# The last stage in tiles of 128 tokens, its weights prepared in an earlier stage, the second attention's units ordered by batch

### Which function is being tuned?

```python
# x: (2, 1024, 512); concat: heads of the second attention, put together
x = x + (concat @ Wo + bo)                      # _L1_xattn_ref, last line
lhs = _layernorm(x)
lhs_scale = max(abs(lhs), over each token's 512) / 127
rhs_scale = max(abs(rhs), over each column's 512) / 127
q_lhs = clip(round(lhs / lhs_scale), -127, 127)
q_rhs = clip(round(rhs / rhs_scale), -127, 127)
x = x + (q_lhs @ q_rhs) * lhs_scale * rhs_scale
```

### What was edited?

The two weights are loaded and prepared inside the stage of the shift rows, by a new class whose parts every engine calls behind its own work there; rhs is handed to the kernel transposed, so that its first turning falls away. The second attention takes its units batch by batch (the four groups of batch entry 0, then those of 1), and after the sixth store the attention loads the output of chunk 0 for the last stage. In the last stage, quantised tokens are float16, are turned tile by tile and multiplied tile by tile, with double or triple buffers; normalising, scaling by the inverse scale, and the eviction of the product with the token's scale are on ScalarE; one reduction with absolute value takes the place of a maximum and a minimum; the product with the column scales is a separate VectorE pass; stores go out in halves of a chunk. In the diff below, semaphore declarations and most of the removed lines are left out (they stand in the functions above).

```diff
-def shift_rows(nc, name, const, sets, first, scr, segments):
+def shift_rows(nc, name, const, sets, first, scr, segments, io=None, product=None):
...
+        if product:
+            product.buffers(s)
...
+                if product:
+                    product.vector(dve)
...
+                if product:
+                    product.tensor(pe, const["ident"][:])
...
+                if product:
+                    product.scalar(act, const["ident"][:])
...
+                if product:
+                    product.load(sp, io)
...
-def attention(nc, name, const, scr, units, slots, depth):
+def attention(nc, name, const, scr, units, slots, depth, product=None):
...
+                    if product and do is store and stores(w) == HG + 2:
+                        for k, sem in enumerate(stored):
+                            sp.wait_ge(sem, 32 * len(range(k, HG, len(stored))))
+                        product.load_first(sp, scr)
...
-def quantised_product(nc, io, scr, const, out):
+class Product:
+    def __init__(self, s):
+        self.wo = [s.sb(f"wo{n}", [P, CT, C], F16) for n in "hl"]
+        self.rq = s.sb("rq", [P, CT, C], F16)
+        self.srow = s.sb("srow", [P, C], F32)
+        self.ident16 = s.sb("ident16", [P, P], F16)
+        self.ya = [s.sb(f"ya{n}", [P, CT, CH], F16) for n in "hl"]
+    def buffers(self, s):
+        self.w32 = s.sb("w32", [P, CT, C], F32)
+        self.rt = s.sb("rt", [P, CT, C], F32)
+        self.rtq = s.sb("rtq", [P, CT, C], F16)
+        self.wide = s.sb("wide", [P, CT, P], F32)
+        self.mx, self.sc, self.inv = (s.sb(n, [P, CT], F32) for n in ("mx", "sc", "inv"))
+        self.bank = s.pb("bank", [P, CT + 1, CH])
+    def load(self, sp, io):
+        sp.dma_start(self.rt[:], rearranged_weight(io["L1_ffn_rhs"])).then_inc(self.r_loaded, 16)
+        sp.dma_start(self.w32[:], rearranged_weight(io["L1_xattn_Wo"])).then_inc(self.w_loaded, 16)
+    def load_first(self, sp, scr):
+        for part, src in zip(self.ya, ("YH", "YL")):
+            sp.dma_start(part[:], chunk_of(scr[src], 0)).then_inc(self.y_loaded, 16)
+    def vector(self, dve):
+        dve.wait_ge(self.r_loaded, 16)
+        dve.tensor_reduce(self.mx[:], self.rt[:], AX.X, ALU.max, apply_absolute_value=True).then_inc(self.rs, 1)
+        dve.tensor_scalar(self.sc[:], self.mx[:], 1e-12, 1.0 / INT8_MAX, ALU.max, ALU.mult).then_inc(self.rs, 1)
+        dve.reciprocal(self.inv[:], self.sc[:]).then_inc(self.rs, 1)
+        for j in range(CT):
+            dve.tensor_scalar(self.rt[:, j, :], self.rt[:, j, :], self.inv[:, j:j + 1], ROUND, ALU.mult, ALU.add).then_inc(self.rs, 1)
+        dve.tensor_scalar(self.rt[:], self.rt[:], ROUND + INT8_MAX, ROUND - INT8_MAX, ALU.min, ALU.max).then_inc(self.rs, 1)
+        dve.tensor_scalar(self.rtq[:], self.rt[:], -ROUND, None, ALU.add).then_inc(self.rtq_done, 1)
+        dve.tensor_copy(self.wide[:], self.sc[:].unsqueeze(2).to_broadcast([P, CT, P])).then_inc(self.wide_done, 1)
+        dve.wait_ge(self.wh_done, 1)
+        dve.scalar_tensor_tensor(out=self.wo[1][:], in0=self.w32[:], scalar=WS, in1=self.wo[0][:], op0=ALU.mult, op1=ALU.subtract).then_inc(self.wl_done, 1)
+    def tensor(self, pe, ident):
+        pe.wait_ge(self.rtq_done, 1)
+        pe.wait_ge(self.ident_done, 1)
+        for k in range(CT):
+            for j in range(CT):
+                mm = pe.matmul(self.bank[:, k, j * P:(j + 1) * P], self.rtq[:, j, k * P:(k + 1) * P], self.ident16[:], start=True, stop=True,
+                               skip_group_check=True)
+            mm.then_inc(self.turned, 1)
+        pe.wait_ge(self.wide_done, 1)
+        for j in range(CT):
+            mm = pe.matmul(self.bank[:, CT, j * P:(j + 1) * P], self.wide[:, j, :], ident, start=True, stop=True, skip_group_check=True)
+        mm.then_inc(self.turned, 1)
+    def scalar(self, act, ident):
+        act.activation(self.ident16[:], ident, ACT.Copy).then_inc(self.ident_done, 1)
+        act.wait_ge(self.w_loaded, 16)
+        act.activation(self.wo[0][:], self.w32[:], ACT.Copy, scale=WS).then_inc(self.wh_done, 1)
+        for k in range(CT):
+            act.wait_ge(self.turned, k + 1)
+            act.activation(self.rq[:, k, :], self.bank[:, k, :], ACT.Copy).then_inc(self.read, 1)
+        act.wait_ge(self.turned, CT + 1)
+        act.activation(self.srow[:], self.bank[:, CT, :], ACT.Copy).then_inc(self.read, 1)
+def quantised_product(nc, io, scr, const, pre, out):
...
+        x = s.sb("x", [P, 3, TT, C], F32)
+        xn = s.sb("xn", [P, 2, TT, C], F32)
+        xq = s.sb("xq", [P, 2, TT, C], F16)
+        xt = s.sb("xt", [P, 2, CT, P], F16)
+        res = s.sb("res", [P, 2, TT, C], F32)
+        ya = [pre.ya, [s.sb(f"ya{n}", [P, CT, CH], F16) for n in "hl"]]
+        top, inv, back = (s.sb(n, [P, TT], F32) for n in ("top", "inv", "back"))
+        scale = s.sb("scale", [P, 2, TT], F32)
+        turn = s.pb("turn", [P, 2, CT, P])
+        prod = s.pb("prod", [P, 2, CH])
...
+                def load_y(c):
+                    if c >= 2:
+                        sp.wait_ge(y_done, (c - 1) * TT)
+                    for part, src in zip(ya[c % 2], ("YH", "YL")):
+                        sp.dma_start(part[:], chunk_of(scr[src], c)).then_inc(y_loaded[c % 2], 16)
                 def load_x(c):
+                    if c >= 3:
+                        sp.wait_ge(res_done, (c - 2) * TT)
+                    sp.dma_start(x[:, c % 3], scr["X2"][c]).then_inc(x_loaded[c % 3], 16)
+                def store(c):
+                    for h in range(0, TT, HALF):
+                        sp.wait_ge(res_done, c * TT + h + HALF)
+                        sp.dma_start(out_c[c][:, h:h + HALF, :], res[:, c % 2, h:h + HALF, :]).then_inc(stored[c % 2], 16)
                 load_x(0)
                 sp.dma_start(bo[:], row_of(io["L1_xattn_bo"])).then_inc(b_loaded, 16)
-                load_next(1)
-                over_turns(turn, sp)
-                sp.wait_ge(stored, START + 16 * NX)
+                load_y(1)
+                load_x(1)
+                load_x(2)
+                load_y(2)
+                load_y(3)
+                store(0)
+                load_x(3)
+                for c in range(1, NX):
+                    store(c)
+                for sem in stored:
+                    sp.wait_ge(sem, 32 * NX // 2)
+                def project(c):
+                    if c:
+                        pe.wait_ge(y_loaded[c % 2], 32 * ((c + 1) // 2))
                     for j in range(TT):
+                        if c:
+                            pe.wait_ge(x3_done, (c - 1) * TT + j + 1)
                         t = slice(j * P, (j + 1) * P)
+                        mm = split_product(pe, proj[:, j, :], tiles(ya[c % 2][0], t), tiles(ya[c % 2][1], t), tiles(pre.wo[0]), tiles(pre.wo[1]), CT)
+                        mm.then_inc(y_done, 1)
+                def transposed(n):
+                    c, t = n // TT, n % TT
+                    pe.wait_ge(xq_done, n + 1)
+                    if n >= 2:
+                        pe.wait_ge(t_read, n - 1)
                     for k in range(CT):
+                        mm = pe.matmul(turn[:, n % 2, k, :], xq[:, c % 2, t, k * P:(k + 1) * P], pre.ident16[:], start=True, stop=True,
+                                       skip_group_check=True)
+                    mm.then_inc(t_done, 1)
+                def product(n):
+                    pe.wait_ge(t_read, n + 1)
+                    if n >= 2:
+                        pe.wait_ge(f_read, n - 1)
+                    for k in range(CT):
+                        mm = pe.matmul(prod[:, n % 2, :], xt[:, n % 2, k, :], pre.rq[:, k, :], start=k == 0, stop=k == CT - 1)
+                    mm.then_inc(f_done, 1)
+                pe.wait_ge(pre.wl_done, 1)
+                pe.wait_ge(pre.read, CT + 1)
+                pe.wait_ge(pre.y_loaded, 32)
+                project(0)
+                project(1)
+                for i in range(NX):
+                    if i + 2 < NX:
+                        project(i + 2)
+                    for t in range(TT):
+                        transposed(i * TT + t)
+                        if t:
+                            product(i * TT + t - 1)
+                    product(i * TT + TT - 1)
             @block.scalar
             def _(act):
@@ -1701,119 +1756,133 @@
                     act.wait_ge(s.var_ready, c + 1)
                     act.activation(s.std[:], s.var[:], ACT.Sqrt).then_inc(s.std_ready, 1)
+                def normalised(c):
+                    act.wait_ge(norm_ready, c + 1)
+                    if c >= 2:
+                        act.wait_ge(xq_done, (c - 1) * TT)
+                    for j in range(TT):
+                        act.activation(xn[:, c % 2, j, :], x[:, c % 3, j, :], ACT.Identity, bias=back[:, j:j + 1], scale=s.rstd[:, j:j + 1]).then_inc(normed, 1)
+                def in_steps(c):
+                    act.wait_ge(inv_ready, c + 1)
+                    for j in range(TT):
```

(188 more changed lines are left out.)

92 lines of the change are left out of this document (removed).

### What does the profiler show before the change?

How to read it: one execution, slowest core, us unless ns; L and a number is a source line. 1 busy time by engine, 2 the same in 40 slices (tenths; PEclk the granted TensorE clock), 3 DMA queues, 4 the chain that set the end, 5 groups by cost and what they waited for, 6 DMA issues and landing times. The chain is left out here.

```text
span 2328.5 us, 51373 instructions
## 1 busy us (share of the span) xinstructions
PE 2081.5 (89%) x22236; PEld 903.0 (39%) x22236; DVE 1632.4 (70%) x1962; ACT 1394.2 (60%) x1649; POOL 243.4 (10%) x256
## 2 busy tenths in 40 slices
PE   6996999499999999999679999999399999999775
PEld 3443444143443444443234444444134333333242
DVE  4555544399999999999553333331389999999797
ACT  3222322299999999999441303031199999999621
POOL 2232222000000000000021111110000000000033
PEclk9998999699999999999789999999799999999897
DMA  4556432524034134222241202000323232220141
GB/s 162 199 190 205 143 109 91 140 57 106 26 83 106 39 70 106 53 56 47 87 122 64 73 1 73 1 20 18 97 61 70 70 70 70 70 61 11 66 139 73
DMA packets 158158, 192.16 MB, mean 83 GB/s; under 512 B 17528, under 2 KB 120192, under 8 KB 156896
## 3 DMA queue, kind: packets, MB, share of 16 engines
q1 hardware_dynamic: 157920, 188.76, 28.8%
HBM read 117.15 MB, written 71.50 MB: 81 GB/s over the span
## 5 line engine op out<-in xcount | busy, mean ns | idle before, releaser
L1002 ACT ACTIVATE att_pt<-att_sc 128x1024 f32<-128x1024 f32 (+1 forms) x1216 | 1098.0, 1042 | 30.4 <-PE att_sc L909 20.4
L1029 DVE TENSOR_TENSOR att_acc<-att_acc,att_pt 128x1024 f32<-128x1024 f32 (+3 forms) x816 | 893.8, 1156 | 16.4 <-ACT att_pt L1002 16.3
L905 PE MATMUL att_sc<-keys_ctx_q,keys_ctx_k 97*32 97x512 f16 x8192 | 547.9, 382 | 48.9 <-DMA keys_ctx_q<-M 42.9
L923 PE MATMUL att_po<-att_pt,keys_ctx_v 128*32 128x512 f32 x4096 | 529.0, 592 | 0.0
L905 PEld LDWEIGHTS att_sc<-keys_ctx_q,keys_ctx_k 97*32 97x32 f16 x8192 | 211.3, 96 | 494.9 <-issue 270.6
L923 PEld LDWEIGHTS att_po<-att_pt,keys_ctx_v 128*32 128x32 f32 x4096 | 123.5, 110 | 100.7 <-issue 0.8
L1029 DVE TENSOR_TENSOR att_acc<-att_pt 128x1024 f32<-128x1024 f32 (+1 forms) x96 | 108.9, 1176 | 74.5 <-ACT att_pt L1002 74.5
L934 PE MATMUL att_pden<-att_pt,const_ones 128*32 128x256 f32 x1600 | 125.0, 388 | 0.0
L1490 DVE TENSOR_TENSOR ffn_htl<-ffn_h,ffn_hth 128x512 f16<-128x512 f32 x64 | 48.5, 766 | 100.8 <-POOL ffn_hth L1421 100.8
L1495 DVE SCALAR_TENSOR_TENSOR ffn_tmp<-ffn_main,ffn_b 128x512 f32<-128x512 f32 x16 | 11.1, 691 | 130.1 <-PE ffn_main L162 130.1
L160 PE MATMUL ffn_main<-ffn_w2h,ffn_hth 128*128 128x512 f16 x256 | 97.7, 382 | 2.0 <-DVE ffn_htl L1490 2.0
(11 more groups left out here) (223 smaller groups left out, 2685.8 us busy)
## 6 DMA issues: line engine op xcount, KB each, us to landing
VC<-ctx_v SPq DMA_DIRECT2D x16, 1024.0 KB, 4.2
keys_ctx_v<-VC SPq DMA_DIRECT2D x16, 1024.0 KB
keys_ctx_k<-KH SPq DMA_DIRECT2D x32, 384.0 KB, 9.3
KH<-ctx_kh SPq DMA_DIRECT2D x16, 512.0 KB, 3.0
KL<-ctx_kl SPq DMA_DIRECT2D x16, 512.0 KB, 4.0
keys_ctx_q<-QH SPq DMA_DIRECT2D x64, 128.0 KB, 9.8
ffn_w<-in_L_ffn_W_dram SPq DMA_DIRECT2D x8, 1024.0 KB, 5.6
keys_ctx_k<-KL SPq DMA_DIRECT2D x16, 384.0 KB, 9.3
```

Source lines behind the costliest of these rows:

```text
L905: mm = pe.matmul(sc[keys, 2 * (u % SLOTS) + h, cut:CH], seg.k[:, kt // TT, head, kt % TT * P + band * D:kt % TT * P + (band + 1) * D], seg ...
L923: mm = pe.matmul(po[part, cut:CH], seg.v[:, kt, part], exps(i)[:, h, cut:CH], start=first, stop=last, skip_group_check=True)
L1002: act.activation(exps(i)[:, 2 * pair:2 * pair + 2, cut:CH], sc[:, 2 * (u % SLOTS):2 * (u % SLOTS) + 2, cut:CH], ACT.Exp, scale=EXP_SCALE). ...
L1029: dve.tensor_tensor(a[:, heads, cut:CH], other[:, heads, cut:CH], p[:, heads, cut:CH], ALU.add).then_inc(add_done, 1)
```

### How fast was the old version?

| | before |
|---|---|
| time, median of 3 runs (lowest to highest) | 2327.9 us (2321.13 to 2329.93) |
| profiled execution: its own time, its span | 2330.18 us, 2328.5 us |
| busy over the span: PE, DVE, ACT, POOL | 2081.5 (89%), 1632.4 (70%), 1394.2 (60%), 243.4 (10%) us |
| stage of the shift rows, first operation to the attention's first load | 1665.5 to 1688.9 us |
| last attention operation on DVE; first load of the last stage | 2199.5 us; 2203.0 us |
| end of the last POOL operation; end of the span | 2323.2 us; 2328.5 us |

### What was expected?

The prediction took the kernel as running stage after stage, a change being worth what it takes off its stage. Its terms summed to 7 - 14 - 15 - 4 = -26 us, giving 2302 us, range 2290 to 2314.

### Did it help?

The edit saved 0.66% of the run time.

The changed kernel takes 2311.34 us (median of 7 runs, 2307.08 to 2316.03), beside 2327.11 us of the kernel before (7 runs, 2321.13 to 2329.93). The ratio is 0.9934, 95% interval 0.9918 to 0.9949: 15.8 us faster by the medians. The profiled execution took 2307.08 us, at the fast edge of its runs, with a span of 2305.0 us. So the two spans differ by 23.5 us, more than the times do. Of this, 6.4 us arose before the first operation of the shift rows (1665.5 us before, 1659.1 us after), in stages whose code is the same.

The account below looks back on a forecast made before the run.

Parts of the forecast that it names:

- The shift rows pay 7 us for 2 MB in the queue ahead of M: Shift rows: weight loads ahead of the stores of M add 7 us; the weights' preparation there is mostly hidden.
- Preparation out of the last stage saves 14 us: Start of the last stage: its first 24 us of weight preparation shrink to roughly 10 us, 14 us saved.
- The chunk period falls from 22.9 to 18 us, three times 5 us: Last stage: less VectorE work per chunk, but TensorE limits the period to about 18 us; 15 us saved in all.
- The tail behind the last rounding shrinks by 4 us: End of the last stage: some 17 us in four serial blocks overlap by tiles, 4 us saved.
- The clock staying at 0.71: Last stage: low clock doubles a projection, period stays 23 us, shift rows cost 15 us; about 2330 us, no separate chance.
- The order of units moves nothing: Second attention: the changed order of units moves nothing but 1 MB of early loads; no term in the sum.

### Why the change gained 15.8 us, and where the forecast of 26 us was too high

The main cause of the gain is that the last stage no longer prepares the weights. VectorE's first residual operation comes 8.7 us after that stage begins instead of 24.0 us, 15.3 us saved, while the preparation ran in the shadow of the wait for M in the shift rows' stage (done at 1675.7 us, with M loaded from 1688.05 us). That stage grew by 5.6 us, so the move is worth 9.7 us by the traces. It was measured by itself: with the preparation put into a serial stage of 17.0 us ahead of the last one, and all else as changed, the kernel took 2321.64 us (ratio 0.9976, interval 0.9963 to 0.9989) instead of 2311.34 us (0.9934, interval 0.9918 to 0.9949). The rest, about 5 us in time and 7.5 us by the stage's profile, is everything else in the last stage together: the pipeline over tiles, the passes moved to ScalarE, the single reduction. No run separates them.

Point by point:

- **The shift rows pay 7 us for 2 MB in the queue ahead of M.** Right in mechanism: 5.6 us (23.4 to 29.0 us). With the two loads alone added to the kernel before, the stage took 27.9 us, and that the compute stays hidden is seen in the trace. Most of it shows before the stores of M are issued: 13.5 us after the stage's first operation instead of 8.9 us, single issues behind the weights taking up to 1.62 us. In the Trainium skill, the page "DMA: Bandwidth & Descriptors", section "Queues, rings and completion order", says that each of the DMA engines takes the descriptors of a ring in order; the trace fits that, SyncE having waited 9.9 us for M's four stores of 16 KB, issued from 1672.6 us behind several MB of loads, though it does not show the order by itself.
- **Preparation out of the last stage saves 14 us.** Right: 15.3 us.
- **The chunk period falls from 22.9 to 18 us, three times 5 us.** This step failed. The way from chunk 0's residual to chunk 3's fell from 63.5 to 54.5 us, 9.0 us and not 15. What it left out is the wait for a buffer: three buffers serve four chunks, so chunk 3's load waited for the whole of chunk 0's residual add and was issued at 2257.95 us, and VectorE idled 7.7 us in a period of 25.9 us. With a fourth buffer that period is 18.1 us, the way 47.6 us (15.9 us less than before), the stage 96.2 us instead of 102.7 us, and the kernel 2298.72 us (0.9876, interval 0.9859 to 0.9892). That the 15 us come out there is in part luck, as two further errors nearly cancel. The 22.9 us were read from two later periods; the first was 17.7 us, so the base was 5.2 us too large. And the first two new periods are 14.1 and 14.5 us, 7.4 us less than twice 18 us: they hold no product with the column scales, which takes VectorE 4.6 us a chunk. The 18 us are right for the one period that holds every pass.
- **The tail behind the last rounding shrinks by 4 us.** Right: 17.9 to 13.9 us (from the end of the last rounding operation, 2310.65 us before and 2291.14 us after, to the end of the span). Left out of the sum was the stretch ahead of it: from chunk 3's first residual operation to the end of its rounding it took 20.2 us before and 25.7 us after, 5.5 us more, which eats that saving. Where the time went is read from the rows of the changed kernel's timeline (start, us, engine):

```profile
2274.26 4.63 DVE L1868 TENSOR_TENSOR qnt_res<-qnt_res,keys_srow 128x512 f32<-128x512 f32 x4
2278.81 2.27 DVE L1850 TENSOR_REDUCE qnt_top<-qnt_xn 128x4 f32<-128x2048 f32 x1
...
2281.32 0.18 DVE L1854 RECIPROCAL qnt_inv<-qnt_scale 128x4 f32<-128x4 f32 x1
...
2287.37 2.31 DVE L1858 TENSOR_SCALAR qnt_xn<-qnt_xn 128x2048 f32<-128x2048 f32 x1 [1.12 <-ACT qnt_xn L1769]
```

```profile
2284.20 0.69 ACT L1782 ACTIVATE qnt_res<-qnt_prod,qnt_scale 128x512 f32<-128x512 f32 x1 [0.36 <-PE qnt_prod L1736]
2284.79 2.55 ACT L1769 ACTIVATE qnt_xn<-qnt_xn,qnt_inv 128x512 f32<-128x512 f32 x4
```

The last chunk's reduction stands on VectorE behind chunk 1's product with the column scales (4.63 us), and its scaling pass on ScalarE behind chunk 2's results: the inverse scale is ready at 2281.5 us, the pass starts at 2284.8 us. The passes moved to ScalarE are longer (2.93 and 2.55 us for a chunk, 1.92 and 1.68 to 2.42 us on VectorE before), and the rounding pass takes 2.31 us instead of 1.22 us beside a running GpSimd add. How much each of these adds was not measured, and they do not simply add up: with four buffers and GpSimd's final adds cut to one column, the rounding pass took 1.23 us and VectorE's product with the column scales 2.49 us, but the stretch was 26.2 us, for 25.9 us with four buffers and full adds. There the inverse scale was ready 5.1 us before ScalarE began the scaling pass, which again started right behind chunk 2's last result; those results had in part waited for TensorE's products (1.5, 1.0 and 0.6 us). So ScalarE's order, and not the contention, is what the traces point to.

- **The clock staying at 0.71 was the strongest way to the other side.** It did not come about: 0.73 in the stage's first 8.7 us, then 1.00 for 23 us. Later the granted clock was 0.80 (2234 to 2251 us), 1.00 (to 2265.5 us) and 0.66 to 0.73 in the last 39.5 us; the kernel before had 0.67 to 0.70 in its last 37.5 us, so the clock hardly tells the two kernels apart there.
- **The order of units moves nothing.** The second attention took 514.1 and 514.2 us, the load of chunk 0's output inside it included. That the last stage needs no load of it at its head was not tried by itself.

Summed over the touched stretches the traces show 5.6 - 15.3 - 9.0 + 1.5 = -17.2 us, which agrees with the measured 15.8 us. The 8.8 us between this sum and the forecast of -26 us are 6.0 us of the periods and 5.5 us of the last chunk's stretch, less 1.4 us of the shift rows and 1.3 us of the preparation. The other 6.4 us between the two spans lie ahead of every changed line; in six traces of kernels with the same code up to the shift rows, that stage began at 1656.8 to 1665.5 us. What stays open is how much of the about 13 us that the fourth buffer gained in the timed runs is its own: its stage and the shift rows show 7.5 us, and the other 5 us are of the size of the spread between executions.

### What carries over to other kernels?

When preparation is moved ahead of a stage, look for a stage whose end is a DMA wait, and price the bytes that are put in front of that DMA: here 17 us of serial preparation cost 5.6 us there. In a pipeline of few turns, read the period of every turn and which passes it holds (here 14 us without, 18 us with one more pass), count buffers against chunks, and follow the last turn from its first operation to the end: here much of what the shorter periods gained was given back by one buffer wait of 7.7 us and by a last chunk whose passes stood behind other chunks' work in two in-order engines.

### What did the runs show of the hardware that was not expected?

VectorE and GpSimd slow each other in some passes and not in others. A VectorE product of two float32 tiles in SBUF (128x512) took 0.69 us alone and 1.07 us on average over the sixteen of the changed kernel, most of them beside GpSimd's adds; a rounding pass over 128x2048 took 1.22 us alone and 2.31 us beside them, and GpSimd's add 1.26 us alone and up to 1.71 us. With the final add cut to one column, products and rounding passes were at 0.69 and 1.22 us. The residual operation, which reads PSUM and SBUF, took 0.67 to 0.69 us with GpSimd busy or idle, and the reduction of 128x2048, with one input in SBUF, 2.27 to 2.29 us. In the kernel before, two kinds of operation on four elements a partition (L1600 and L1602) took 0.16 and 0.17 us alone and about 1.2 us beside GpSimd's adds. In the Trainium skill, the page "SBUF — State Buffer", section "SBUF: two separate sides", calls the port pair that the two engines share an exclusive lock, taken by a VectorE operation in a two-port mode or with two SBUF inputs; the trace agrees for the operations with two SBUF inputs, which grew, and for the one with a PSUM input (0.67 to 0.69 us), which did not; that the rounding pass runs in a two-port mode no row says, but it goes over 128x2048 in 1.22 us where the reduction of the same tile takes 2.27 us.
